# Sixteen pad blocks: sixteen plain transfers of SyncE in place of sixteen indirect stores of GpSimd

## The chip, the cores and the metric

The kernel runs on one core of a Trainium2 chip (trn2). The metric is the device time of one execution in microseconds (us). The core has five engines with a queue of instructions each: TensorE (PE, matrix products), VectorE (DVE), ScalarE (ACT), GpSimd (POOL) and SyncE (SP, which here only starts transfers and waits). They meet through semaphores. Transfers go through 16 DMA engines that all queues share.

## The reference

The input `x` is 128 graphs of 128 nodes with 128 features (f32), `adj` the 128x128 integer adjacency of each graph, with values 0 and 1.

```python
x = x + gnn(layernorm(x), adj, a0..a3, bias)
x = x + ffn(layernorm(x), gate_w, gate_b, w1, w2, w3)

gnn: e_k = leaky(einsum('bid,bjd->bij', h * a_k, h)),  k = 0..3
     alpha = sigmoid(e_k where adj == k + 1, else -inf);  alpha @ h + bias
ffn: logits = x @ gate_w + gate_b;  top 2 of 16 experts, probabilities normalised over the two
     expert e: (silu(x @ w1[e]) * (x @ w2[e])) @ w3[e]      # 128 -> 256 -> 128
     sum of the two experts' outputs, weighted
```

## The kernel before, in words

**Two halves in one loop.** The graphs are taken in 32 groups of four (`GROUPS`, `GB`). For each group the first half computes the graph part, the second norm, the gate and the two chosen experts of each of its 512 tokens. GpSimd then scatters the group's 1024 rows (the normalised token, the number of the row that its output goes to, and the weight: `ROW` = 130 floats, 520 bytes) into the DRAM tensor `xs` ("dispatched"), in eight indirect stores of 128 rows (steps D0 to D3, line 442). Each expert has its own area in `xs`; `run` (in SBUF) holds the next free row of each. The second half takes `xs` in tiles of 128 rows of one expert: SyncE loads a tile into one of 16 buffers `xg` (lines 378 to 380), TensorE transposes it and makes the three products, and GpSimd scatters the 128 output rows to the DRAM tensor `y` ("expert_rows") with one indirect store (line 457), four tiles behind. There are 271 tiles, 0 to 270.

**The list of tiles.** Which tile comes next depends on the data. After each group VectorE (steps SLOT, LIST, LISTB) appends to `tiles` the tiles that have become full; after the last group it appends the last 38, partly filled ones among them. SyncE reads the row number of each tile from `tiles` into a register (`value_load`) and TensorE its expert.

**The pads.** In a partly filled tile the rows behind the last dispatched one must be harmless. After the last group each expert therefore gets 128 rows of zeros (`padx`, 16 blocks of 128 x 130) stored from its next free row on; the block's field of the output row points to rows of `y` that nobody reads. VectorE makes the row numbers (step PADS, lines 997 to 1001: `padx`'s field and `pslot` = `run` + partition number, both signalled by `s_padi`), and GpSimd makes 16 indirect stores (lines 445 to 451), each adding 16 to `s_pads`.

**What sets the order.** `ORDER` is written by hand. It has eight tile slots ("F", 0) to ("F", 7), and the steps of the first half stand between them, each with a number: how many positions it lags. Position p handles tiles 8(p - 6) to 8(p - 6) + 7, so position 34 has tiles 224 to 231 and position 35 begins with tile 232. PADS has lag 3 and stands before ("F", 2): the last group (31) is padded in position 34, on GpSimd behind the last dispatch (D3) and ahead of the output store of tile 222. Every engine runs its own share of the same order. SyncE runs ahead of TensorE as far as its waits let it: at the first tile of each position it waits for the list (line 370) and for the dispatches (lines 372 and 374), and at position 35, which is tile 232, for all pads as well:

```python
if isinstance(s, int) and u == GROUPS + 3:      # line 375
    sp.wait_ge(s_pads, 16 * E)
row = sp.value_load(tiles[0:1, 1, bass.ds(tile(s, c), 1)], ...)
wait(sp, s_y[c % YRING], 16 * lap(s, c - RING, YRING))
sp.dma_start(xg[c % RING][:, :], xs[bass.ds(row * P, P), :])...
```

**The early sums.** The output is x1 plus the two rows of `y` of each token, group by group. From tile 232 on, 20 of the 32 groups may already be summed beside the tiles (`early_load`, lines 312 to 330). SyncE waits once for the stores of tiles 0 to 223 (line 328) and then loads one group of `y` (512 KB) behind every second tile. VectorE adds, ScalarE stores the group to the output. The other 12 groups follow behind the last tile.

Of the kernel before, what the change touches and what calls it, by code (L numbers as in the profile page):

```python
# [6 lines left out]
G, P, D = 128, 128, 128  # L7
E, HID = 16, 256
KINDS = 4
GB = 4  # L10
GROUPS = G // GB
# [6 lines left out]
DUMMY = E * CAP  # L18
# [9 lines left out]
LIST = TILES + LAST  # L28
# [4 lines left out]
EARLY = 20  # L33
COVER = 27
# [12 lines left out]
def build(nc, x, adj, a0, a1, a2, a3, bias, gate_w, gate_b, w12d, w3d, out):  # L47
# [3 lines left out]
    with ExitStack() as ctx:  # L51
        def sb(name, shape, dt=F32):
            return ctx.enter_context(nc.sbuf_tensor(name, shape, dt))
# [47 lines left out]
        padx = sb("padx", [P, E, ROW])  # L101
        padi = sb("padi", [P, E], I32)
        padi2 = sb("padi2", [P, E], I32)
        pslot = sb("pslot", [P, E], U32)

        part = sb("part", [P, E + 1])
        full = [sb(f"full{b}", [P, E + 1]) for b in range(2)]
# [94 lines left out]
        def wait(eng, s, count):  # L202

            if not isinstance(count, int) or count > 0:
                eng.wait_ge(s, count)
# [6 lines left out]
        def bc(ap, shape):  # L212
# [14 lines left out]

        ALL = 1000
        ORDER = [("F", 0), ("T1", 0), ("LISTB", 3), ("X1", 1), ("MIX", ALL), ("NY", 1), ("LOG", 2), ("EVA", 0), ("D2", 3),
                 ("F", 1), ("LOAD", 0), ("E0", 0), ("EVB", 0), ("NB", 1), ("MIX", 8), ("D3", 3), ("PADS", 3),  # L230
                 ("F", 2), ("E1", 0), ("EVC", 0), ("LG", 2), ("RA", 2), ("CP0", 0), ("MIX", ALL), ("HX", 2),
                 ("F", 3), ("E2", 0), ("CP1", 0), ("MIX", ALL), ("H2A", 1),
                 ("F", 4), ("E3", 0), ("PREF", 2), ("CP2", 0), ("MIX", ALL), ("GT", 2), ("H2B", 1), ("ADJ", -1),
                 ("F", 5), ("CP3", 0), ("SLOT", 2), ("MIX", ALL), ("H1A", -1),
                 ("F", 6), ("T2", 1), ("LIST", 2), ("MIX", ALL), ("MASK", -1), ("TANH", 0), ("D0", 2),
                 ("F", 7), ("OUT", 0), ("LROW", 2), ("NX", -2), ("MIX", ALL), ("H2T", 1), ("H1B", -1), ("D1", 2)]

        FIRST_ORDER = [step for step in ORDER if step[0] != "F"]
# [47 lines left out]
        SO = 5  # L286
# [9 lines left out]
        @block.sync  # L296
        def _(sp):
            def load_x(u, b):
                sp.dma_start(xall[:, bass.ds(u * (GB * D), GB * D)].rearrange("p (g d) -> p g d", g=GB),
                             x[:, bass.ds(u * GB, GB), :]).then_inc(s_x[b], 16)  # L300

            def load_adj(u, b):
                sp.dma_start(adji[b][:, :].rearrange("p (g d) -> p g d", g=GB),
                             adj[:, bass.ds(u * GB, GB), :]).then_inc(s_adj[b], 16)

            held = []
            y_g = y[0:2 * TOKENS, :].rearrange("(u p r) d -> p u (r d)", p=P, r=2 * GB)

            def load_y(g, r):
                sp.dma_start(yin[r].rearrange("p g c d -> p (g c d)"), y_g[:, bass.ds(g, 1), :].rearrange("p u r -> p (u r)")).then_inc(s_yin[r], 16)  # L310

            def early_load(q):

                if q == FIRST_SUM:

                    sp.wait_ge(s_e, KINDS * GROUPS)
                    sp.wait_ge(s_tanh, GROUPS)
                    sp.wait_ge(s_go, GROUPS)
                    sp.wait_ge(s_lg, GROUPS)
                    sp.wait_ge(s_early, 4)  # L320
                    held.append(sp.value_load(early[0:1, 0:1], min_val=0, max_val=1))
                g, odd = divmod(q - FIRST_SUM, 2)
                if 0 <= g < EARLY and not odd:
                    with sp.If(held[0] == 1):
                        if g == 0:

                            for r in range(YRING):
                                sp.wait_ge(s_y[r], 16 * (TPG * (COVER + 1) // YRING))
                        if g >= 4:
                            sp.wait_ge(s_a2, g - 3)  # L330
                        load_y(g, g % 4)

            load_x(0, 0)
            load_adj(0, 0)
            sp.dma_start(acol[:, 0:1], a0).then_inc(s_small, 16)
            sp.dma_start(acol[:, 1:2], a1).then_inc(s_small, 16)
            sp.dma_start(acol[:, 2:3], a2).then_inc(s_small, 16)
            sp.dma_start(acol[:, 3:4], a3).then_inc(s_small, 16)
            sp.dma_start(biasr[:, :], bias.rearrange("(a d) -> a d", a=1).to_broadcast([P, D])).then_inc(s_small, 16)
            sp.dma_start(gbr[:, :], gate_b.rearrange("(a d) -> a d", a=1).to_broadcast([P, E])).then_inc(s_small, 16)  # L340
            sp.dma_start(gw[:, :], gate_w).then_inc(s_small, 16)
            load_x(1, 1)
            load_adj(1, 1)
            sp.wait_ge(s_x[0], 16)
            load_x(2, 0)
            sp.dma_start(w12[:, :], w12d).then_inc(s_w, 16)
            sp.dma_start(w3s[:, :], w3d).then_inc(s_w, 16)

            sp.wait_ge(s_pad0, 1)
            sp.dma_start(xs[DUMMY:DUMMY + E * P, :].rearrange("(e p) r -> p e r", p=P), padx[:, :, :]).then_inc(s_dummy, 16)  # L350
            sp.wait_ge(s_dummy, 16)

            def body(step, s, b, c):
                u = s * 2 + b
                if step == "LOAD":
                    if not (isinstance(s, int) and u + 2 >= GROUPS):

                        wait(sp, s_adjb, u + 1)
                        apart(sp)
                        load_adj(u + 2, b)  # L360
                    if not (isinstance(s, int) and u + 3 >= GROUPS):

                        wait(sp, s_x[1 - b], (s + b) * 16 + 16)
                        apart(sp)
                        load_x(u + 3, 1 - b)
                if step == "F" and has(s, c):
                    if (c + TPG * LAG) % TPG == 0:

                        if not (isinstance(s, int) and u - 3 > GROUPS):
                            wait(sp, s_list, u - 3)  # L370
                            apart(sp)
                            wait(sp, s_d0[b], (s - 1) * (GB * 16))
                            apart(sp)
                            wait(sp, s_d1[b], (s - 1) * (GB * 16))
                        if isinstance(s, int) and u == GROUPS + 3:
                            sp.wait_ge(s_pads, 16 * E)

                    row = sp.value_load(tiles[0:1, 1, bass.ds(tile(s, c), 1)], min_val=0, max_val=XS_ROWS // P - 1)
                    wait(sp, s_y[c % YRING], 16 * lap(s, c - RING, YRING))
                    sp.dma_start(xg[c % RING][:, :], xs[bass.ds(row * P, P), :]).then_inc(s_xg[c % RING], 16)  # L380
                if step == "F" and isinstance(s, int):
                    early_load(tile(s, c))

            program(sp, body)


            for r in range(YRING):
                last = max(t for t in range(TILES) if t % YRING == r)
                sp.wait_ge(s_y[r], 16 * (last // YRING + 1))
            with sp.If(held[0] == 0):  # L390
                for r in range(4):
                    load_y(r, r)
                with sp.Fori(1, EARLY // 4) as t:
                    for r in range(4):
                        sp.wait_ge(s_a2, t * 4 + (r - 3))
                        load_y(t * 4 + r, r)
            with sp.Fori(EARLY // 4, GROUPS // 4) as t:
                for r in range(4):
                    sp.wait_ge(s_a2, t * 4 + (r - 3))
                    load_y(t * 4 + r, r)  # L400
# [3 lines left out]
        def _(pool):  # L404
# [28 lines left out]
            def body(step, s, b, c):  # L433
                u = s * 2 + b
                if step in ("D0", "D1", "D2", "D3"):
# [5 lines left out]
                    for n in range(2 * int(step[1]), 2 * int(step[1]) + 2):  # L441
                        nc.gpsimd.indirect_dma_start(  # L442
                            out=xs[:, :], out_offset=bass.IndirectOffsetOnAxis(ap=slot[b][:, n:n + 1], axis=0),
                            in_=hx[b][:, n * ROW:(n + 1) * ROW], in_offset=None).then_inc((s_d0 if n < GB else s_d1)[b], 16)
                if step == "PADS" and isinstance(s, int) and u == GROUPS - 1:

                    pool.wait_ge(s_padi, 2)
                    for e in range(E):
                        nc.gpsimd.indirect_dma_start(  # L449
                            out=xs[:, :], out_offset=bass.IndirectOffsetOnAxis(ap=pslot[:, e:e + 1], axis=0),  # L450
                            in_=padx[:, e, :], in_offset=None).then_inc(s_pads, 16)
                if step == "F" and has(s, c - DEPTH):

                    o = c - DEPTH
# [275 lines left out]
        def _(dve):  # L730
# [236 lines left out]
            def body(step, s, b, c):  # L967
# [22 lines left out]
                    chains.append(select(s, b, int(step[2])))  # L990
                if step == "LIST":
                    chains.append(append(u, b, isinstance(s, int) and u == GROUPS - 1))
                if step == "PADS" and isinstance(s, int) and u == COVER:
                    decide(u)
                if step == "LISTB":
                    chains.append(append_rows(u, isinstance(s, int) and u == GROUPS - 1))
                if step == "PADS" and isinstance(s, int) and u == GROUPS - 1:

                    dve.wait_ge(s_dummy, 16)
                    v.tensor_copy(padx[:, :, D:D + 1].bitcast(U32), padi2[:, :]).then_inc(s_padi, 1)  # L1000
                    v.tensor_scalar(pslot[:, :], run[:, 0:E], iop[:, 0:1], None, ALU.add).then_inc(s_padi, 1)
                if step == "MASK":
                    wait(dve, s_adjb, u + 1)
                    wait(dve, s_sel, u * KINDS)
# [88 lines left out]
```

## Time and profile before

| | us |
|---|---|
| median of 3 runs | 831.06 |
| fastest and slowest run | 830.33, 832.76 |
| profiled execution, its own time | 824.37 |
| its span in the profile | 822.6 |
| TensorE busy | 718.4 (87%) |
| VectorE busy | 587.2 (71%) |
| ScalarE busy | 590.2 (72%) |
| GpSimd busy | 546.7 (66%) |

The span is what the profiled times below count in; 1.8 us of the profiled execution lie around it. SP has no busy share, as starting a transfer and reading a register are not counted as work, but its instructions are in the trace (SPq). Busy shares are means over the whole span; the change concerns one stretch of it.

### The profile page before, as it was taken

How to read it: one execution, taken by the hardware profiler on the slowest of the kernel's cores; microseconds unless marked ns; L12 is line 12 of the kernel's file. 1: busy time of each engine (PE TensorE's matmuls, PEld its weight loads, DVE VectorE, ACT ScalarE, POOL GpSimd, SP SyncE). 2: the span in 40 equal slices, each digit the busy share in tenths (PEclk: the TensorE clock that was granted, in tenths of full speed). 3: DMA queues.
4: the chain of work that ended last, by engine and by line, in shares of the span. 5: the costliest groups of instructions: out<-in, count | busy, mean ns of one | idle time of the engine just before them, and what ended most of it. 6: DMA issues, size and time to landing. Idle time of an engine off the chain costs nothing.

```text
span 822.6 us, 24018 instructions
## 1 busy us (share of the span) xinstructions
PE 718.4 (87%) x5035; PEld 564.2 (69%) x5068; DVE 587.2 (71%) x2840; ACT 590.2 (72%) x1426; POOL 546.7 (66%) x564
## 2 busy tenths in 40 slices
PE   5787799999999999999999999999999794199930
PEld 4687777778777777777777777777777463166620
DVE  6688888787878787878787878788877441055636
ACT  3566588888888888888888888888886553067720
POOL 2034557777777777777777777777777777757630
PEclk9899999999999999999999999999999887599975
DMA  8612233333333333333333333333222222399958
GB/s 293 211 47 85 70 105 95 104 99 105 105 103 103 103 103 103 103 103 103 103 103 103 103 103 103 103 106 93 81 75 80 78 79 66 89 295 320 304 183 353
DMA packets 78258, 104.10 MB, mean 127 GB/s; under 512 B 16000, under 2 KB 52864, under 8 KB 77936
## 3 DMA queue, kind: packets, MB, share of 16 engines
q1 hardware_dynamic: 56208, 59.06, 25.7%
q0 software_dynamic: 17376, 35.90, 12.1%
q10 hardware_dynamic: 4608, 8.39, 2.7%
q8 instruction: 26, 0.43, 0.2%
q14 instruction: 40, 0.33, 0.1%
HBM read 57.97 MB, written 45.32 MB: 126 GB/s over the span
## 4 chain that ended last, share of the span: by engine, by line
PE 67%; POOL 9%; issue 8%; DMA 4%; DVE 3%; SPq 0%; ACT 0%; DVEq 0%; POOLq 0%; ACTq 0%
PE bH L585 24%; PE bO L596 12%; PE bE L489 12%; PE bXH L577 6%; POOL expert_rows L457 4%; PE bXH L573 4%; PE bE L501 3%; PE bR L517 3%; POOL dispatched L442 3%; DMA al_h2T<-expert_rows 2%; POOL dispatched L449 2%; PE bE L509 1%; PE bT L477 1%; DMA xg<-dispatched 1%; DMA dispatched<-hx,slot 1%
## 5 line engine op out<-in xcount | busy, mean ns | idle before, releaser
L442 POOL DMA_INDIRECT dispatched<-hx,slot x256 | 249.9, 976 | 139.5 <-issue 86.1
L457 POOL DMA_INDIRECT expert_rows<-yo,xg x271 | 275.9, 1018 | 100.3 <-issue 78.8
L585 PE MATMUL bH<-w,xh 128*128 x542 | 282.0, 602 | 3.0 <-issue 2.3
L596 PEld LDWEIGHTS bO<-w3s,xh 128*128 128x128 f32 x1084 | 162.6, 192 | 139.5 <-issue 137.8
L1017 DVE TENSOR_TENSOR hid<-sl,bH 128x256 f32<-128x256 f32 x271 | 112.1, 414 | 140.8 <-ACT sl L700 128.0
L696 ACT ACTIVATE xh<-bXH 128x384 f32<-128x384 f32 (+1 forms) x274 | 131.9, 482 | 53.6 <-PE bXH L577 44.6
L596 PE MATMUL bO<-w3s,xh 128*128 x1084 | 168.0, 278 | 2.6 <-ACT yo L704 1.5
L700 ACT ACTIVATE sl<-bH 128x256 f32<-128x256 f32 x271 | 103.4, 382 | 69.5 <-PE bH L585 63.9
L489 PE MATMUL bE<-sc,hT 128*128 128x128 f32 x1024 | 139.9, 281 | 1.3 <-ACT sc L624 1.0
L489 PEld LDWEIGHTS bE<-sc,hT 128*128 128x128 f32 x1024 | 127.7, 196 | 3.6 <-ACT sc L624 2.4
L704 ACT ACTIVATE yo<-bO,xg 128x128 f32<-128x128 f32 x271 | 99.5, 367 | 23.2 <-PE bO L596 9.8
L573 PE MATMUL bXH<-ident,xg 128*128 128x128 f32 x271 | 77.9, 287 | 35.8 <-DMA xg<-dispatched 34.4
L577 PE MATMUL bXH<-ident,hid 128*128 128x128 f32 x542 | 104.9, 276 | 0.0
L858 DVE COPY_PREDICATED sel_lk<-mask,bE 128x512 f32<-128x512 uint16 x96 | 70.2, 731 | 38.2 <-PE bE L489 37.7
L585 PEld LDWEIGHTS bH<-w,xh 128*128 128x128 f32 x542 | 82.6, 193 | 6.8 <-issue 6.8
L624 ACT ACTIVATE sc<-bT,acol 128x512 f32<-128x512 f32 x128 | 82.6, 685 | 0.0
L577 PEld LDWEIGHTS bXH<-ident,hid 128*128 128x128 f32 x542 | 67.7, 142 | 1.2
L628 ACT ACTIVATE hx<-xall,nmr,rs 128x128 f32 (+1 forms) x128 | 55.6, 484 | 16.3 <-DVE nmr L792 13.0
L573 PEld LDWEIGHTS bXH<-ident,xg 128*128 128x128 f32 x271 | 40.9, 151 | 38.0 <-issue 34.0
L749 DVE BATCH_NORM_STATS2 st<-xall 128x6 f32 (+1 forms) x256 | 55.3, 275 | 5.0 <-DMA xall<-in_x 4.7
L628 ACT ACTIVATE hN<-xall,nmr,rs 128x128 f32 (+1 forms) x128 | 55.9, 491 | 2.7 <-DVE nmr L792 2.7
L501 PE MATMUL bE<-hN,al_h2T 128*128 128x128 f32 x256 | 35.3, 282 | 12.3 <-ACT al_h2T L676 11.0
(110 smaller groups left out, 883.9 us busy)
## 6 DMA issues: line engine op xcount, KB each, us to landing
xg<-dispatched SPq DMA_DIRECT2D x271, 65.0 KB
xall<-in_x SPq DMA_DIRECT2D x32, 256.0 KB
adji<-in_adj_t SPq DMA_DIRECT2D x32, 256.0 KB
sc<-expert_rows SPq DMA_DIRECT2D x16, 512.0 KB, 5.6
out_x<-xall ACTq DMA_DIRECT2D x32, 256.0 KB
expert_rows<-yo,xg POOLq DMA_INDIRECT x271, 2.2
w<-in_w SPq DMA_DIRECT2D x1, 4096.0 KB, 15.3
dispatched<-hx,slot POOLq DMA_INDIRECT x256, 2.3
```

Source lines behind the costliest of these rows:

```text
L442: nc.gpsimd.indirect_dma_start(out=xs[:, :], out_offset=bass.IndirectOffsetOnAxis(ap=slot[b][:, n:n + 1], axis=0), in_=hx[b][:, n * ROW:(n ...
L457: nc.gpsimd.indirect_dma_start(out=y[:, :], out_offset=bass.IndirectOffsetOnAxis(ap=xg[o % RING][:, D:D + 1].bitcast(U32), axis=0), in_=yo ...
L489: last = nc.tensor.matmul(bE[:, k % 2, g * P:(g + 1) * P], hT[:, g * P:(g + 1) * P], sc[:, k, g * P:(g + 1) * P], start=True, stop=True)
L573: last = nc.tensor.transpose(bXH[:, 0:P], xg[x_ % RING][:, 0:D], ident[:, :])
L577: last = nc.tensor.transpose(bXH[:, (1 + h) * P:(2 + h) * P], hid[t_ % 2][:, h * P:(h + 1) * P], ident[:, :])
L585: nc.tensor.matmul(bH[h_ % 2][:, :], xh[h_ % 2][:, 0:P], w12[:, bass.ds(e * (2 * HID), 2 * HID)], start=True, stop=True).then_inc(s_hp, 1)
L596: last = nc.tensor.matmul(bO[:, 0:D], xh[(c - 1) % 2][:, (1 + h) * P:(2 + h) * P], w3s[:, bass.ds(e * (2 * D) + h * D, D)], start=(h == 0) ...
L628: return nc.scalar.activation(into, xall[:, bass.ds(u * (GB * D) + g * D, D)], ACT.Identity, bias=nmr[:, n:n + 1], scale=rs[:, n:n + 1])
L696: nc.scalar.activation(xh[c % 2][:, lo:hi], bXH[:, lo:hi], ACT.Copy).then_inc(s_xh, 1)
L700: nc.scalar.activation(sl[h_ % 2][:, :], bH[h_ % 2][:, 0:HID], ACT.Silu).then_inc(s_sl, 1)
L704: nc.scalar.activation(yo[o_ % YRING][:, :], bO[:, 0:D], ACT.Copy, scale=xg[o_ % RING][:, D + 1:D + 2]).then_inc(s_yo, 1)
L1017: v.tensor_tensor(hid[h_ % 2][:, :], sl[h_ % 2][:, :], bH[h_ % 2][:, HID:2 * HID], ALU.mult).then_inc(s_hid, 1)
```

## The change

The row numbers of the 16 blocks are copied to one partition as integers (`pad_at`), one position earlier in the order (lag 2, ahead of ("F", 7) of position 33). SyncE reads each into a register and starts a plain transfer of the block, at the head of position 35 and ahead of its waits for the list and the dispatches. GpSimd's 16 indirect stores are gone. The decision on the early sums, which shared the step PADS, keeps its place under the name EARLY.

```diff
-        pslot = sb("pslot", [P, E], U32)
+        pad_at = sb("pad_at", [1, E], I32)
 ...
-                 ... ("D3", 3), ("PADS", 3),
+                 ... ("D3", 3), ("EARLY", 3),
 ...
-                 ("F", 6), ("T2", 1), ("LIST", 2), ("MIX", ALL), ("MASK", -1), ("TANH", 0), ("D0", 2),
+                 ("F", 6), ("T2", 1), ("LIST", 2), ("MIX", ALL), ("MASK", -1), ("TANH", 0), ("D0", 2), ("PADS", 2),
 ...
+            def store_pads():
+                sp.wait_ge(s_padi, 2)
+                for e in range(E):
+                    at = sp.value_load(pad_at[0:1, e:e + 1], min_val=0, max_val=DUMMY - P)
+                    sp.dma_start(xs[bass.ds(at, P), :], padx[:, e, :]).then_inc(s_pads, 16)
 ...
                     if (c + TPG * LAG) % TPG == 0:
+                        if isinstance(s, int) and u == GROUPS + 3:
+                            store_pads()
                         if not (isinstance(s, int) and u - 3 > GROUPS):
                             wait(sp, s_list, u - 3)
 ...
-                if step == "PADS" and isinstance(s, int) and u == GROUPS - 1:
-                    pool.wait_ge(s_padi, 2)
-                    for e in range(E):
-                        nc.gpsimd.indirect_dma_start(
-                            out=xs[:, :], out_offset=bass.IndirectOffsetOnAxis(ap=pslot[:, e:e + 1], axis=0),
-                            in_=padx[:, e, :], in_offset=None).then_inc(s_pads, 16)
 ...
-                if step == "PADS" and isinstance(s, int) and u == COVER:
+                if step == "EARLY" and isinstance(s, int) and u == COVER:
                     decide(u)
 ...
                     v.tensor_copy(padx[:, :, D:D + 1].bitcast(U32), padi2[:, :]).then_inc(s_padi, 1)
-                    v.tensor_scalar(pslot[:, :], run[:, 0:E], iop[:, 0:1], None, ALU.add).then_inc(s_padi, 1)
+                    wait(dve, s_so, u * SO + SO)
+                    v.tensor_copy(pad_at[:, :], run[0:1, 0:E]).then_inc(s_padi, 1)
```

## Rows read from the trace of the kernel before

**Rows 1.** Stretches: length, busy time (instructions) of each engine, clock, DMA share, GB/s

```profile
680.00:690.00 10.00, 8.19 (x46) 5.59 (x44) 2.52 (x6) 6.38 (x17) 7.56 (x9) 1.00 0.22 69
690.00:700.00 10.00, 0.00 (x0) 0.00 (x0) 0.00 (x0) 0.00 (x0) 7.56 (x9) 0.52 0.15 50
700.00:710.00 10.00, 0.00 (x0) 0.00 (x0) 0.00 (x0) 0.00 (x0) 7.56 (x9) 0.50 0.15 50
710.00:720.00 10.00, 3.72 (x13) 2.56 (x14) 0.42 (x1) 1.24 (x3) 7.21 (x8) 0.61 0.48 137
720.00:730.00 10.00, 10.00 (x55) 6.78 (x55) 5.07 (x11) 7.19 (x18) 5.97 (x6) 1.00 0.93 274
760.00:780.00 20.00, 20.00 (x110) 13.60 (x109) 12.47 (x24) 14.61 (x36) 13.59 (x12) 1.00 0.97 313
```

**Rows 2.** Timeline of PE: start, us, line, operation, count, idle time before and releaser

```profile
687.59 0.61 PE L596 MATMUL bO<-w3s,xh 128*128 x4
715.00 0.45 PE L573 MATMUL bXH<-ident,xg 128*128 128x128 f32 x1 [26.80 <-DMA xg<-dispatched]
719.45 0.30 PE L573 MATMUL bXH<-ident,xg 128*128 128x128 f32 x1 [1.28 <-DMA xg<-dispatched]
721.12 0.27 PE L573 MATMUL bXH<-ident,xg 128*128 128x128 f32 x1
```

**Rows 3.** Waits of SP's queue, 640 to 822 us: total, times, longest

```profile
SPq L376 <- DMA dispatched<-padx,pslot: 27.9, 1, 27.9
SPq L328 <- DMA expert_rows<-yo,xg: 0.8, 1, 0.8
```

**Rows 4.** Timeline of POOL, same columns as rows 2

```profile
689.49 0.97 POOL L442 DMA_INDIRECT dispatched<-hx,slot  x1 [0.30 <-issue]
690.76 0.97 POOL L449 DMA_INDIRECT dispatched<-padx,pslot  x1 [0.31 <-issue]
709.82 0.97 POOL L449 DMA_INDIRECT dispatched<-padx,pslot  x1 [0.30 <-issue]
711.10 0.96 POOL L457 DMA_INDIRECT expert_rows<-yo,xg  x1 [0.30 <-issue]
712.37 0.97 POOL L457 DMA_INDIRECT expert_rows<-yo,xg  x1 [0.30 <-issue]
```

**Rows 5.** The chain that ended last, in order of time, and transfers from issue to landing

```profile
712.37 2.68 DMA expert_rows<-yo,xg
716.25 3.06 DMA xg<-dispatched
dispatched<-hx,slot POOLq DMA_INDIRECT x256, 2.3
dispatched<-padx,pslot POOLq DMA_INDIRECT x16, 2.4
```

**Rows 6.** Timeline of SP's queue

```profile
653.33 1.43 SPq L380 DMA_DIRECT2D xg<-dispatched  x2
680.65 0.33 SPq L380 DMA_DIRECT2D xg<-dispatched  x1
712.92 0.33 SPq L380 DMA_DIRECT2D xg<-dispatched  x1
715.13 0.34 SPq L310 DMA_DIRECT2D sc<-expert_rows  x1
```

**Rows 7.** Lines 378 and 380 on SP: duration ns min/median/max; the first is the whole span

```profile
L378 SPq TENSOR_LOAD <-tiles x271: 262/269/1100, 95.1 to 774.3; - x136
L378 SPq TENSOR_LOAD <-tiles x1: 267/267/267, 653.7 to 653.7; - x1
L380 SPq DMA_DIRECT2D xg<-dispatched x24: 332/333/1027, 96.1 to 145.7; - x24
```

**Rows 8.** The tensor `padx`: its first store, and landing of all 17, min/median/max

```profile
L350 SPq DMA_DIRECT2D dispatched<-padx x1: 407/407/407, 10.3 to 10.3; - x1
DMA to landing us min/median/max: 2.3/2.4/20.5
```

**Rows 9.** Timeline of DVE

```profile
672.90 0.14 DVE L832 TENSOR_TENSOR tailf<-tailf,upto 1x1 f32<-1x1 f32 x1
676.93 0.23 DVE L1001 TENSOR_SCALAR pslot<-run,iop 128x16 uint32<-128x16 f32 x1
```

More of the change, by code:

```diff
@@ L229, in build @@
         ORDER = [("F", 0), ("T1", 0), ("LISTB", 3), ("X1", 1), ("MIX", ALL), ("NY", 1), ("LOG", 2), ("EVA", 0), ("D2", 3),
-                 ("F", 1), ("LOAD", 0), ("E0", 0), ("EVB", 0), ("NB", 1), ("MIX", 8), ("D3", 3), ("PADS", 3),
+                 ("F", 1), ("LOAD", 0), ("E0", 0), ("EVB", 0), ("NB", 1), ("MIX", 8), ("D3", 3), ("EARLY", 3),
                  ("F", 2), ("E1", 0), ("EVC", 0), ("LG", 2), ("RA", 2), ("CP0", 0), ("MIX", ALL), ("HX", 2),
```

## The prediction

> **What bounds the kernel now.** I read the page first, then the busy time by stretch, then TensorE's timeline around the hole that this showed, then SP's waits and timeline, and last GpSimd's. TensorE works nearly all the time up to 688 us, stands still from there to 715 us, works again at 10.00 us of 10 from 720 us on, and stops near 788 us, after which only sums and stores follow. The reader is to see in [rows 1] that between 690 and 710 us no engine but GpSimd does anything, and that the DMA engines are at 0.15. TensorE's timeline gives the hole: the last product begins at 687.59, the next transpose at 715.00, after 26.80 us of waiting for a tile load [rows 2]. That is tile 232, the first of position 35. SP's longest wait says why it was late: 27.9 us on line 376, for the pads [rows 3]. GpSimd's row shows those pads: it works without a pause, ends the last dispatch (started at 689.49) and starts 16 pad stores from 690.76 to 709.82 [rows 4], one each (709.82 - 690.76)/15 = 1.27 us. The last lands 2.3 us later [rows 8], at 712.1, SP goes on, and starts the load of tile 232 at 712.92 [rows 6], 0.8 us later, which is one reading of the list. It lands at 715.00, when TensorE begins. So the path here is POOL, its 16 stores, one landing, SP, one load, TensorE.
>
> **What the change removes.** The 16 stores held GpSimd for 16 x 1.27 = 20.3 us. Behind them, at 711.10 and 712.37, stood the output stores of tiles 222 and 223 [rows 4]: they move to 690.76 and 692.03. The last landed 2.68 us after its issue [rows 5], at 715.05, and SP stood 0.8 us for it [rows 3] between the load of tile 232 and the first load of `y` at 715.13 [rows 6]. This wait goes too: the landing will be at 692.03 + 2.68 = 694.7.
>
> **What is late next.** Tile 232 waits for three things: the list, the last dispatch and the pads. The list was complete at 673.0, as below. The last dispatch lands at 689.49 + 2.3 = 691.8 [rows 4, 5], unchanged, since GpSimd is paced by itself up to there. So if the pads cost nothing, SP would go on at 691.8 in place of 712.1: 20.3 us is the most that this wait can give.
>
> **What it adds on SP.** SP issued the load of tile 231 at 680.65 [rows 6] and then had nothing but waits. The pads come right there. Their row numbers are ready: VectorE ends the last group's list at 672.90 + 0.14 = 673.0 [rows 9], the two copies follow at once, and its wait for `run` has been met by then since the list was made from `run`. Each pad is a register load, some register arithmetic with a bounds check and one transfer: the same sequence as a tile load, whose addresses also are a register number times a row's bytes. The trace has that sequence without any wait: two loads from 653.33 on take 1.43 us, the second being 0.33 of it, so one comes 1.43 - 0.33 = 1.10 us after the other [rows 6]. Of this 0.267 are the register load [rows 7] and 0.33 the transfer's instruction. I take 1.10 us a pad. From the issue at 680.65, the 16th is issued at 680.65 + 16 x 1.10 = 698.25. Nothing queues behind these on SP but the load of tile 232, which needs them anyway.
>
> **Landing.** No plain store of a single block is in the trace. The nearest rows: GpSimd's stores of the same block land in 2.3 to 2.4 us [rows 5, 8], a tile load of the same 65 KB in 715.00 - 712.92 = 2.1 us [rows 2, 6]. I take 2.35, as it is a write to the same place; the last pad lands at 698.25 + 2.35 = 700.6. The queue must also keep up with one block in 1.10 us. The first store of `padx` carries all 16 blocks on SP's queue and lands after 20.5 us [rows 8], with the weights' loads ahead of it in the queue: at most 20.5/16 = 1.28 us a block. If that were the rate, the pads, the first issued at 681.75, would be down at 681.75 + 20.5 = 702.3, 1.7 us later. With engines at 0.15 busy there I don't expect it.
>
> **Both ends for one pad.** Below: the transfer's own instruction and the register load alone, 0.33 + 0.27 = 0.60 us, would make 680.65 + 9.6 + 2.1 = 692.4, nearly the 691.8 of the dispatch. Above: if each transfer's instruction took its longest in the trace, 1.027 in place of 0.333 [rows 7], a pad would take 1.79 us and the last be down at 711.6. I stay at 1.10, which is a measured whole sequence.
>
> **A rule that speaks against it.** The register load took 0.267 us in the row, and 0.269 in the median of 271, at most 1.100 [rows 7]. The Trainium skill, page DMA: Bandwidth & Descriptors, section Latency and other measured facts, puts the floor of such a load at about 600 ns. By that rule, an estimate, a pad would cost 1.10 + 0.33 = 1.43 us and the 16 some 5.3 us more than by the row. The trace of this kernel has it at less than half, and the measured row decides here.
>
> **Other edits at nothing.** VectorE loses the 0.23 us operation [rows 9] and gets a copy of 16 numbers in its place, both copies some 4 us earlier. They push one product with silu by about 0.3 us; the hole after 688 us absorbs that, and without the hole it would cost at most that 0.3 us. EARLY stands where PADS stood. GpSimd's output stores 222 to 227 finish by 699 us in place of 719; TensorE doesn't wait for them.
>
> **The sum.** SP goes on at 700.6 in place of 712.1: 11.5 us. The 0.8 us wait for the output store ahead of the first `y` load goes as well, and that load stands ahead of the load of tile 233 on SP (716.25, landing 3.06 us later [rows 5]; TensorE at 719.45 [rows 2]). So tile 233 starts 11.5 + 0.8 = 12.3 us earlier, at about 707.1. From there TensorE takes a tile in 721.12 - 719.45 = 1.67 us, nearly all of it busy [rows 1, 2], and what it, SP and the transfers do is the same sequence from the same start, so the whole rest moves. The clock doesn't change the sum: it read 0.50 of full (the lower level, 1.2 GHz) while TensorE idled, 0.61 in the restart and 1.00 (2.4 GHz) after [rows 1]; a hole of 15 us in place of 27 has the same restart. The profiled execution (span 822.6, own time 824.37) goes to 824.37 - 12.3 = 812.1. The median of the runs shown is 831.06, which is 6.7 above the profiled one; the saving is a stretch of waiting and I take it off unchanged: 831.06 - 12.3 = 818.8 us.
>
> **The rivals.**
> The pads are cheap and the dispatch is the bound. SP needs about 0.60 us a pad, and all are down when the last dispatch is, at 691.8 to 692.4. For it: half of the 1.10 us are gaps and register arithmetic that may be less for a fixed address. Against: the tile loads have the same parts, and none in the catch-up came faster. Gain about 20 us: 811 us. Chance 0.08.
> The register load is slow for this tensor or at this time. The pad takes 1.43 us and the last is down at 680.65 + 22.9 + 2.35 = 705.9, gain 6.2 + 0.8 = 7.0: 824.1 us. For it: single loads took up to 1.100. Against: the median of 271. Chance 0.10. It is the size that the rule of the skill above would give.
> The queue takes writes slowly, and each transfer's instruction is at its longest, 1.027: down at 711.6, gain 0.5 + 0.8 = 1.3: 829.8, no change. Chance 0.04.
> The other side: SP's transfers into DRAM at a register's address follow each other only when each has landed. Place: between the 16 transfers of `store_pads`. Price: 1.10 + 2.35 = 3.45 us a pad, the last down at 680.65 + 55.2 = 735.9, 23.8 us after 712.1, less the 0.8: 23.0 slower, 854 us. It is slower than before as soon as a pad costs over (712.1 + 0.8 - 2.35 - 680.65)/16 = 1.87 us. For it: no row of such a store. Against: tile loads at register addresses follow at 1.10 us though each needs about 2.1 to land, so the queue holds several. Chance 0.04.
> The change doesn't do what it says, if SP reached the pads late, being held by its ring of tile buffers: against it stands the issue of tile 231 at 680.65, from which I count. No chance of its own.
>
> **How the numbers follow.** The forecast, 818.8, has 0.74; by itself it spans 0.95 to 1.20 us a pad and landings of 2.1 to 2.6 us, so 816 to 821, and some more for the median of another set of runs, of which those before differ by 2.4 us. The range 814 to 824.5 takes in the slower register load and the queue at 1.28 us a block; left out are the cheap pads and the last two rivals, 0.16 together. A measurement of this kernel can tell about 0.3%, 2.5 us, from no change. Faster by more: 0.74 + 0.08 + 0.10 = 0.92. Within it: 0.04. Slower: 0.04.
>
> **What would show it.** Right: no pad stores on POOL, its output stores at 1.27 us from 690.8 on; 16 transfers out of `padx` on SP from about 681.8 to 698.3 at 1.10 us; SP's wait on the pads some 2.3 us long and ending near 700.6; TensorE's hole from 688 to about 703.5; tiles at the same pace behind it. The spacing of the 16 transfers decides between the forecast and all rivals. It would be wrong if that spacing were elsewhere, or if the rest behind tile 233 took longer than before.

## The result and the profile after

| | kernel before | changed kernel |
|---|---|---|
| median of this measurement, us | 830.69 (826.67 to 832.76, 4 runs) | 816.89 (816.03 to 817.83, 4 runs) |
| profiled execution: own time, span, us | 824.37, 822.6 | 817.32, 815.6 |

The ratio of the times is 0.984 with a 95% interval of 0.9801 to 0.9879, which lies wholly below 1: 13.8 us less between the medians, where 12.3 was forecast, and 816.9 us where 818.8 was. The two profiled executions differ by only 7.0 us of span. The rows say why. The kernel before, run 19 times more beside the first experiments, had a median of 828.78 us (823.21 to 835.42), so its profiled execution, at 824.37, was among its quick ones. (The ratios here and below are those of the record, with their intervals; in the experiments they differ by up to 0.3% from the quotient of the two medians.)

The busy time by stretch of the changed kernel (length, busy time and instructions of PE, PEld, DVE, ACT and POOL, granted clock, DMA share, GB/s) answers to [rows 1]:

```profile
680.00:690.00 10.00, 10.00 (x47) 6.62 (x47) 2.11 (x5) 6.05 (x15) 7.56 (x9) 0.88 0.40 116
690.00:700.00 10.00, 3.93 (x23) 2.71 (x21) 1.26 (x3) 3.16 (x8) 7.56 (x9) 0.80 0.35 110
700.00:710.00 10.00, 3.06 (x9) 1.99 (x9) 0.02 (x1) 0.88 (x2) 1.61 (x2) 0.51 0.36 112
710.00:720.00 10.00, 8.10 (x44) 5.42 (x43) 3.89 (x8) 5.65 (x14) 4.29 (x4) 1.00 0.85 235
```

The hole is still there, between 694 and 707 us, but no stretch of 10 us is empty of TensorE any more. Its timeline (start, length, line, operation, idle time before and its releaser) answers to [rows 2]:

```profile
693.32 0.61 PE L598 MATMUL bO<-w3s,xh 128*128 x4
706.95 0.45 PE L575 MATMUL bXH<-ident,xg 128*128 128x128 f32 x1 [13.01 <-DMA xg<-dispatched]
710.63 0.30 PE L575 MATMUL bXH<-ident,xg 128*128 128x128 f32 x1 [0.50 <-DMA xg<-dispatched]
```

Tile 232 waited 13.01 us in place of 26.80. SP's queue shows what fills the wait; these are its timeline, its two lines of the pads (duration ns min/median/max, first and last start), and its wait for them (total, times, longest), answering to [rows 6, 7, 3]:

```profile
676.38 8.59 SPq L389 DMA_DIRECT2D xg<-dispatched  x8
685.75 17.20 SPq L317 DMA_DIRECT2D dispatched<-padx  x16
705.08 0.36 SPq L389 DMA_DIRECT2D xg<-dispatched  x1
706.53 0.35 SPq L310 DMA_DIRECT2D sc<-expert_rows  x1
...
L316 SPq TENSOR_LOAD <-pad_at x16: 265/272/322, 685.0 to 701.9; - x16
L317 SPq DMA_DIRECT2D dispatched<-padx x16: 332/332/369, 685.8 to 702.6; - x16
...
SPq L385 <- DMA dispatched<-padx: 1.2, 1, 1.2
...
L385 SPq EVENT_SEMAPHORE  x1: 17/17/17, 704.3 to 704.3; - x1
```

The last load of a tile before the pads (231) was issued at 676.38 + 8.59 - 0.33 = 684.64, the first pad 1.11 us later, the 16th at 702.6; SP went on at 704.3, 1.7 us behind the 16th, having stood for the pads only 1.2 us of that. GpSimd's timeline, with [rows 4], has no pads: the output stores of tiles 222 and 223 follow the last dispatch at once.

```profile
693.32 0.97 POOL L451 DMA_INDIRECT dispatched<-hx,slot  x1 [0.30 <-issue]
694.59 0.97 POOL L459 DMA_INDIRECT expert_rows<-yo,xg  x1 [0.31 <-ACT yo L706]
695.86 0.97 POOL L459 DMA_INDIRECT expert_rows<-yo,xg  x1 [0.30 <-issue]
```

**Two clocks to read by.** The last dispatch started at 693.32 here and at 689.49 in the profile before: 3.83 us later. No changed instruction stands ahead of it on GpSimd. 2.22 us of it are there at the very first dispatch, 52.28 us before and 54.50 after, 640 us ahead of the pads:

```profile
54.50 1.13 POOL L451 DMA_INDIRECT dispatched<-hx,slot  x1 [48.27 <-DVEq L925]
```

The other 1.61 us came on the way from there to the last dispatch. Both parts scatter from execution to execution: in the ten profiles of this study the first dispatch starts at 50.05 to 55.09 us, and the last one 637.2 to 644.1 us behind it. The two profiles of kernels whose tile 232 waits for GpSimd's own pad stores have 637.2 and 639.4 us there, the eight others 638.4 to 644.1 us, which overlaps. So times in this stretch have to be taken from the last dispatch on. Counted so, tile 232 started 25.51 us behind it before (715.00 - 689.49) and 13.63 after; tile 233 29.96 before and 17.31 after. The difference at tile 233 is 12.65 us, against 12.3 forecast. Of it 3.83 went on the late dispatch, and from tile 233 to the end the profile after took 104.97 us against 103.15: 12.65 - 3.83 - 1.82 = 7.0, the difference of the spans. In the ten profiles the last of these stretches was 103.1 to 105.5 us, long or short with no regard to how the pads were stored, so I count it as scatter too. Most of the 1.82 us can be seen in the profile after (timelines of SP and PE): one start of a load of `y` took 1.58 us in place of 0.34, and behind it TensorE stood 1.41 us for a tile, a wait that the profile before does not have.

```profile
714.61 1.58 SPq L310 DMA_DIRECT2D al_h2T<-expert_rows  x1
...
717.13 0.30 PE L575 MATMUL bXH<-ident,xg 128*128 128x128 f32 x1 [1.41 <-DMA xg<-dispatched]
```

**Where the 12 us come from.** Counted from the last dispatch, SP went on at 712.1 - 689.49 = 22.6 us before and at 704.3 - 693.32 = 11.0 after. Of these 11.6 us only 15 x (1.27 - 1.12) = 2.2 come from the shorter step between pads and 0.6 from the quicker landing (1.7 in place of 2.3). The other 8.8 come from the start: the first pad was issued 1.27 us behind the last dispatch before (690.76), and 7.57 us ahead of it after (685.75). The new queue is worth more for being idle early than for being faster.

### The profile page after: what moved, and what is told of

Same layout as the page of the kernel before. It is cut to its first block, busy times and chain, and to the rows that moved or that the text cites. A ratio compares the mean times of both kernels' runs of the same rounds, so it can differ in the third digit from the quotient of the medians.

```text
span 815.6 us, 24100 instructions
## 1 busy us (share of the span) xinstructions
PE 717.4 (88%) x5035; PEld 563.6 (69%) x5068; DVE 586.8 (72%) x2840; ACT 591.0 (72%) x1426; POOL 533.5 (65%) x548
## 4 chain that ended last, share of the span: by engine, by line
PE 68%; issue 7%; DMA 5%; POOL 5%; DVE 4%; SPq 3%; ACT 1%; DVEq 0%; POOLq 0%; ACTq 0%
PE bH L587 24%; PE bO L598 12%; PE bE L491 12%; PE bXH L579 6%; PE bXH L575 4%; POOL expert_rows L459 3%; PE bR L519 3%; PE bE L503 3%; POOL dispatched L451 2%; DMA al_h2T<-expert_rows 2%; DMA xg<-dispatched 1%; PE bT L479 1%; DMA dispatched<-hx,slot 1%; PE bE L511 1%; SPq L316 1%
```

## The experiments

All eight kernels were timed against the kernel before. The first four ran in one set and the last four in another; the changed kernel was not timed in the second set, so what is said below of the last four against it compares across sets. The table takes the time from the start of the last dispatch to the start of TensorE's transpose of tiles 232 and 233; those of its rows on which the readings rest most stand with the experiments.

| kernel | median, us | last dispatch at | tile 232 after | tile 233 after |
|---|---|---|---|---|
| before | 828.8 and 828.0 (19 runs each) | 689.49 | 25.51 | 29.96 |
| changed, first measurement | 816.89 | 693.32 | 13.63 | 17.31 |
| changed again | 817.74 | 694.97 | 13.79 | 17.25 |
| four pads on ScalarE | 812.35 | 692.47 | 9.84 | 13.73 |
| every pad twice | 834.28 | 693.31 | 31.25 | 34.69 |
| GpSimd stores as well | 827.68 | 690.90 | 15.13 | 29.55 |
| earlier row numbers alone | 830.65 | 694.53 | 25.48 | 29.96 |
| all registers first | 819.85 | 696.23 | 15.39 | 19.08 |
| 16 more at fixed rows | 825.31 | 690.92 | 23.08 | 26.45 |
| six pads spread on ScalarE | 810.73 | 688.93 | 7.04 | 11.23 |

**The changed kernel again** (no edit).

> The changed kernel as it is, beside the others of this set. Its four runs gave 816.9 us, the kernel before 830.7, while the two profiled executions differ by only 7.0 us of span. Theory A (the two profiled executions entered the last stretch at different times: the last dispatch started at 689.49 us before and at 693.32 after, 3.8 us late by things that lie ahead of any changed instruction, and the change itself is worth some 12 to 13 us): 817 us again, with a ratio to the kernel before near 0.984. Theory B (the profiled pair is typical and the change is worth 7): the kernel before and this one 7 us apart, ratio near 0.991.

It gave 817.74 us (810.4 to 818.88), ratio 0.9836 (0.9767 to 0.9906), some 11 us under the 828.78 of the kernel before in the same set. The last dispatch on POOL, and the starts of tiles 232 and 233 on PE:

```profile
694.97 0.97 POOL L451 DMA_INDIRECT dispatched<-hx,slot  x1 [0.30 <-issue]
...
708.76 0.45 PE L575 MATMUL bXH<-ident,xg 128*128 128x128 f32 x1 [13.17 <-DMA xg<-dispatched]
712.22 0.31 PE L575 MATMUL bXH<-ident,xg 128*128 128x128 f32 x1 [0.23 <-DMA xg<-dispatched]
```

Theory A holds: the two timelines agree within 0.2 us at tile 232 and 0.1 at tile 233. Theory B's ratio of 0.991 lies just outside this interval, and clear of that of the first measurement (0.9801 to 0.9879).

**Four of the pads on ScalarE.**

```diff
-                for e in range(E):                    # SyncE
+                for e in range(12):
 ...
                 if step == "F":                       # ScalarE
+                    if isinstance(s, int) and u == GROUPS + 3 and (c + TPG * LAG) % TPG == 0:
+                        act.wait_ge(s_padi, 2)
+                        for e in range(12, E):
+                            at = act.value_load(pad_at[0:1, e:e + 1], min_val=0, max_val=DUMMY - P)
+                            act.dma_start(xs[bass.ds(at, P), :], padx[:, e, :]).then_inc(s_pads, 16)
```

> ScalarE's queue stores 4 of the 16 pads when it reaches tile 232, SyncE the other 12. Theory A (SP's row of 16 register loads and transfers at 1.12 us each is what tile 232 waits for, one to one): SP's last pad is issued 4 x 1.12 = 4.5 us earlier against its load of tile 231; ScalarE is free from tile 227's output on, starts its four about 1 us later and is done within 4.5 us, just behind SP; tile 232 some 3.9 us earlier, 813 us. Rival (the landing of the last pads or the DMA engines set the time, so that two queues win nothing): 817 us and transfers that land later. Rival (the last dispatch is next and near): at most 8 us could come, so it doesn't bind here.

It gave 812.35 us (811.26 to 815.64), ratio 0.9811 (0.9755 to 0.9867), and 5.4 us below the changed kernel of the same set. The timelines of SP, ScalarE, POOL and PE:

```profile
684.67 12.69 SPq L317 DMA_DIRECT2D dispatched<-padx  x12
700.32 0.36 SPq L389 DMA_DIRECT2D xg<-dispatched  x1
...
693.68 4.04 ACTq L695 DMA_DIRECT2D dispatched<-padx  x4
...
692.47 0.97 POOL L451 DMA_INDIRECT dispatched<-hx,slot  x1 [0.30 <-issue]
...
702.31 0.44 PE L575 MATMUL bXH<-ident,xg 128*128 128x128 f32 x1 [9.58 <-DMA xg<-dispatched]
706.20 0.45 PE L575 MATMUL bXH<-ident,xg 128*128 128x128 f32 x1 [0.46 <-DMA xg<-dispatched]
```

SP's twelve end at 697.4, ScalarE's four at 697.7, and tile 232 comes 3.9 us earlier against the last dispatch than in the changed kernel (9.84 and 13.79). That is the forecast size on the timeline, 3.9 us. The number of pads in SP's row sets the time of tile 232; neither the landing nor the DMA engines did.

**Every pad twice.** The second 16 have a register load each, of numbers made once at the start, and tile 232 waits for all 32.

```diff
+                for e in range(E):
+                    at = sp.value_load(end_at[0:1, e:e + 1], min_val=0, max_val=DUMMY - P)
+                    sp.dma_start(xs[bass.ds(at, P), :], padx[:, e, :]).then_inc(s_pads, 16)
```

> SyncE does 32 register loads and stores in place of 16; the second 16 go to the last 128 rows of each expert's area, which no tile reads. Theory A (SP's issue is the path): 16 x 1.12 = 18 us later, 835 us. Rival (SP's pads lie beside other work, and the gain came from GpSimd being freed of its 16 stores): 817 us, unchanged. Rival (the queue or the engines can't take more than some number of stores at once): spacing above 1.12 us in the second half, over 835 us.

It gave 834.28 us (828.48 to 836.66), ratio 1.006 (1.0028 to 1.0092): slower than the kernel before. SP's and PE's timelines:

```profile
685.59 17.42 SPq L319 DMA_DIRECT2D dispatched<-padx  x16
703.77 16.66 SPq L322 DMA_DIRECT2D dispatched<-padx  x16
722.61 0.36 SPq L394 DMA_DIRECT2D xg<-dispatched  x1
...
724.56 0.45 PE L581 MATMUL bXH<-ident,xg 128*128 128x128 f32 x1 [30.32 <-DMA xg<-dispatched]
```

The second 16 keep a spacing of (16.66 - 0.33)/15 = 1.09 us, tile 232 comes 31.25 - 13.79 = 17.5 us later, and the median is 16.5 us higher. Sixteen more of these on SP cost their full length. It also marks how near the change is to losing: its gain of some 12 us is eleven pads.

**GpSimd stores as well.** SyncE's pads are as in the changed kernel; GpSimd makes 16 stores of its own at the old place, for which nothing waits but the end.

```diff
+                if step == "EARLY" and isinstance(s, int) and u == GROUPS - 1:
+                    pool.wait_ge(s_padi, 2)
+                    for e in range(E):
+                        nc.gpsimd.indirect_dma_start(
+                            out=xs[:, :], out_offset=bass.IndirectOffsetOnAxis(ap=aside[:, e:e + 1].bitcast(U32), axis=0),
+                            in_=padx[:, e, :], in_offset=None).then_inc(s_early_out, 16)
```

> The changed kernel with SyncE's pads as they are, and GpSimd also makes its 16 indirect stores at the old place, to the last 128 rows of each expert's area, which no tile reads. Nothing waits for them but the end. Theory A (two paths ran side by side through the 16 stores: the wait for the pads at tile 232, and the output stores of tiles 222 and 223 behind them, for which SP waits ahead of the first load of y and so ahead of tile 233): tile 232 comes as in the changed kernel, but tile 233 waits for the output store of tile 223, 20.3 us later than in the changed kernel, and comes some 12.5 us later: 829 us, nearly the kernel before. Rival (only the wait for the pads mattered, GpSimd's time is free): 817 us.

It gave 827.68 us (823.51 to 831.96), ratio 0.9991 (0.9956 to 1.0027): the whole gain is gone. PE's timeline, SP's wait (total, times, longest), then SP's and GpSimd's timelines:

```profile
706.03 0.45 PE L586 MATMUL bXH<-ident,xg 128*128 128x128 f32 x1 [15.80 <-DMA xg<-dispatched]
720.45 0.45 PE L586 MATMUL bXH<-ident,xg 128*128 128x128 f32 x1 [11.09 <-DMA xg<-dispatched]
...
SPq L337 <- DMA expert_rows<-yo,xg: 10.8, 2, 9.6
...
716.09 0.35 SPq L312 DMA_DIRECT2D sc<-expert_rows  x1
...
690.90 0.97 POOL L454 DMA_INDIRECT dispatched<-hx,slot  x1 [0.30 <-issue]
692.17 0.97 POOL L461 DMA_INDIRECT dispatched<-padx,aside  x1 [0.30 <-issue]
713.78 0.97 POOL L469 DMA_INDIRECT expert_rows<-yo,xg  x1 [0.30 <-issue]
```

Tile 232 is early (15.13 us behind the last dispatch), and tile 233 is where it was in the kernel before (29.55 against 29.96). The store of tile 223 starts at 713.78; 2.3 us later, at 716.09, SP, which stood for it at line 337, issues the first load of `y`, with the load of tile 233 queued behind. Tile 232 was forecast as in the changed kernel and came 1.3 us later (15.13 against 13.79). So the kernel before had two paths of nearly equal length through GpSimd's 16 stores, one over the pads' landing and one over the output store of tile 223. The profile before shows the second as a wait of 0.8 us [rows 3].

**Earlier row numbers alone.** The kernel before, with VectorE's step at lag 2 and GpSimd's stores in place.

```diff
-                 ... ("D3", 3), ("PADS", 3),
+                 ... ("D3", 3), ("EARLY", 3),
 ...
-                 ... ("TANH", 0), ("D0", 2),
+                 ... ("TANH", 0), ("D0", 2), ("PADS", 2),
```

> The kernel before, with one part of the change alone: VectorE makes the pads' row numbers one position earlier (lag 2, ahead of the seventh slot), GpSimd stores the pads where it did. Theory A (this part does nothing by itself): as the kernel before, 829 us, ratio 1.000 within some 0.4%. Rival (the earlier numbers let the pads start earlier): GpSimd works without a pause up to its pads, so at most nothing; 817 us if the rival were right.

It gave 830.65 us (825.23 to 837.83), ratio 1.0024 (0.9989 to 1.0059): no change that can be told. VectorE writes `pslot` here and not `pad_at`; the place and the added wait are those of the change. Its timelines of DVE, POOL and PE:

```profile
678.11 0.22 DVE L1002 TENSOR_SCALAR pslot<-run,iop 128x16 uint32<-128x16 f32 x1
...
694.53 0.97 POOL L442 DMA_INDIRECT dispatched<-hx,slot  x1 [0.30 <-issue]
695.80 0.97 POOL L449 DMA_INDIRECT dispatched<-padx,pslot  x1 [0.30 <-issue]
...
720.01 0.45 PE L573 MATMUL bXH<-ident,xg 128*128 128x128 f32 x1 [26.27 <-DMA xg<-dispatched]
```

The numbers are ready 17 us ahead of their first use (in the kernel before they already were 13.6 us ahead [rows 9, 4]), and tile 232 comes 25.48 us behind the last dispatch, as before (25.51). It also shows a late last dispatch, 694.53, in a kernel whose GpSimd row is that of the kernel before.

**All registers first.** SyncE reads 16 registers and then starts 16 transfers.

```diff
-                for e in range(E):
-                    at = sp.value_load(pad_at[0:1, e:e + 1], min_val=0, max_val=DUMMY - P)
-                    sp.dma_start(xs[bass.ds(at, P), :], padx[:, e, :]).then_inc(s_pads, 16)
+                for e0 in range(0, E, 16):
+                    ats = [sp.value_load(pad_at[0:1, e:e + 1], min_val=0, max_val=DUMMY - P) for e in range(e0, e0 + 16)]
+                    for i, at in enumerate(ats):
+                        sp.dma_start(xs[bass.ds(at, P), :], padx[:, e0 + i, :]).then_inc(s_pads, 16)
```

> The changed kernel, but SyncE first reads all 16 row numbers into 16 registers and then starts the 16 transfers. Theory A (a pad costs the sum of the instructions of SP, which do one after another whatever their order): register loads at about 0.65 us each, transfers at about 0.47 us each, together 16 x 1.12 = 18 us; 817 us. Rival (the 1.12 us hold a wait of the transfer for the register just read, or of the register load for the transfer just started, which the new order hides): 16 pads in under 14 us, 813 us or less.

It gave 819.85 us (813.28 to 821.21), ratio 0.9892 (0.9835 to 0.995). The register loads and the transfers of the pads, what the transfers of `padx` took to landing (the longest is the store at the start of the kernel), the end of the wait for them, then the last dispatch and tile 232:

```profile
L316 SPq TENSOR_LOAD <-pad_at x16: 261/268/411, 687.4 to 696.0; - x16
L318 SPq DMA_DIRECT2D dispatched<-padx x16: 332/332/827, 696.7 to 705.3; - x16
...
DMA to landing us min/median/max: 1.7/3.8/21.8
...
L386 SPq EVENT_SEMAPHORE  x1: 17/17/17, 708.9 to 708.9; - x1
...
696.23 0.97 POOL L452 DMA_INDIRECT dispatched<-hx,slot  x1 [0.30 <-issue]
...
711.62 0.45 PE L576 MATMUL bXH<-ident,xg 128*128 128x128 f32 x1 [13.83 <-DMA xg<-dispatched]
```

Register loads come 0.57 us apart ((696.0 - 687.4)/15) and transfers as well ((705.3 - 696.7)/15); the last pad is issued 705.3 - 687.4 = 17.9 us behind the first register load, against 702.6 - 685.0 = 17.6 us in the changed kernel. So no time is hidden or won in the issue, as theory A said, and the rival falls. But A's 817 us, the time of the changed kernel, is not met in the rows either: with the transfers so close the last lands 708.9 - 705.3 = 3.6 us after its issue, not 1.7. From the first issue to the last landing the 16 take 12.2 us, 0.76 us a block. Tile 232 comes 1.6 us later than in the changed kernel. So the register loads between the transfers are not lost time altogether: while they run, earlier blocks land.

**Sixteen more at fixed rows.** Behind its 16 pads SyncE starts 16 more transfers, whose addresses are fixed in the program; tile 232 waits for all 32.

```diff
+                for e in range(E):
+                    sp.dma_start(xs[e * CAP + TOKENS:(e + 1) * CAP, :], padx[:, e, :]).then_inc(s_pads, 16)
```

> As the kernel with 32 pad stores, but the second 16, to the last 128 rows of each expert's area, have fixed addresses and so no register load. It measures what of the 1.12 us is the register's. Theory A (the first transfers of the kernel before, at fixed addresses, followed each other at 0.47 us): the second 16 take 16 x 0.47 = 7.5 us, 817.2 + 7.5 = 825 us. Rival (the queue takes a block of 128 rows no faster than about one in 1.1 us, and the register loads hide beside it): 18 us, 835 us.

It gave 825.31 us (823.42 to 829.43), ratio 0.9978 (0.9951 to 1.0004). The added transfers, the end of the wait, and PE:

```profile
L319 SPq DMA_DIRECT2D dispatched<-padx x16: 431/432/433, 700.6 to 707.7; - x16
...
L387 SPq EVENT_SEMAPHORE  x1: 17/17/17, 711.2 to 711.2; - x1
...
714.00 0.45 PE L577 MATMUL bXH<-ident,xg 128*128 128x128 f32 x1 [24.02 <-DMA xg<-dispatched]
```

The spacing is (707.7 - 700.6)/15 = 0.47 us, as theory A said, and the last lands 3.5 us after its issue, as in the kernel above. Tile 232 comes 23.08 - 13.79 = 9.3 us later than in the changed kernel: 7.5 of issue and 1.8 of later landing, which theory A had left out; that the median still met its 825 us is within the scatter of a few us. So of the 1.12 us of a pad some 0.65 are the price of taking its row number from memory, register load and arithmetic together.

**Six pads spread on ScalarE.** SyncE stores ten; ScalarE stores one ahead of its work in each of the slots 2 to 7 of position 34.

```diff
+                    slot_ = (c + TPG * LAG) % TPG
+                    if isinstance(s, int) and u == GROUPS + 2 and slot_ >= 2:
+                        e = 10 + slot_ - 2
+                        if slot_ == 2:
+                            act.wait_ge(s_padi, 2)
+                        at = act.value_load(pad_at[0:1, e:e + 1], min_val=0, max_val=DUMMY - P)
+                        act.dma_start(xs[bass.ds(at, P), :], padx[:, e, :]).then_inc(s_pads, 16)
```

> SyncE stores 10 pads, ScalarE six, one ahead of its work in each of the slots 2 to 7 of position 34, where SyncE would otherwise be the only one to have room. Theory A (SP's row is the path until ScalarE's or the last dispatch's landing takes over): SP's last pad 2 x 1.12 = 2.2 us earlier than with four on ScalarE in one row. ScalarE's six cost the tiles 226 to 231 up to 1.1 us each, but TensorE has 9.6 us of waiting behind tile 231 to lose there: 810 us. Rival (the delay of ScalarE reaches GpSimd's row through the output stores, and with it the last dispatch): 813 us or more.

It gave 810.73 us (807.0 to 814.44), ratio 0.9823 (0.9777 to 0.9869), the lowest median of all, though against the kernel before of its own set the ratio is no better than that of four pads on ScalarE (0.9811). SP's, PE's and POOL's timelines:

```profile
681.11 10.67 SPq L317 DMA_DIRECT2D dispatched<-padx  x10
693.95 0.36 SPq L389 DMA_DIRECT2D xg<-dispatched  x1
...
695.97 0.44 PE L575 MATMUL bXH<-ident,xg 128*128 128x128 f32 x1 [6.43 <-DMA xg<-dispatched]
...
688.93 0.96 POOL L451 DMA_INDIRECT dispatched<-hx,slot  x1 [0.30 <-issue]
```

Tile 232 comes 7.04 us behind the last dispatch, 2.8 earlier than with four pads in one row. The last dispatch itself was not held up. Against four on ScalarE the medians differ by 1.6 us, which their spreads of 4 and 7 us don't separate; that the timeline moved is shown, that the time did is not. Little is left here: the last dispatch lands near 691.2, and SP went on at 693.2.

## Why the prediction was right, and where a term missed

- **The path.** POOL, its 16 stores, the landing, SP, tile 232: held. The rows of the kernel before were those of a quick execution, but the stretch behind the last dispatch was the same in another one (25.48 and 29.96 us in the kernel with earlier row numbers).
- **A pad at 1.10 us.** Measured: (702.6 - 685.75)/15 = 1.12. The sequence of a tile load was the right row. The register load took 0.272 us in the median, against 0.267 in the row. The Trainium skill, page DMA: Bandwidth & Descriptors, section Latency and other measured facts, gives a floor of about 600 ns for it; this trace does not agree, and even the step from one register load to the next, arithmetic included, was 0.57 us in the kernel that reads all registers first. The 32 pads gave 1.09 in the second half.
- **The start of the pads**, behind the load of tile 231 at 684.64: 1.11 us later, as forecast. This head start is most of the gain.
- **The last dispatch unchanged.** Not so in this profile: it started 3.83 us later, as worked out above, and with it the forecast's times on the span's clock (pads from 681.8 to 698.3, TensorE's hole until 703.5) all came late: 685.75 to 702.6, and 706.95. Only their distances held.
- **Landing at 2.35 us.** Missed by 0.65: 704.3 - 702.6 = 1.7. SP's wait, forecast at 2.3 us, was 1.2. The forecast had taken GpSimd's indirect stores of the same block as the nearest row. With 16 x 1.12 in place of 16 x 1.10 it makes 684.64 + 17.9 + 1.7 = 704.3, where the forecast's terms give 684.64 + 17.6 + 2.35 = 704.6. That the sum came within 0.3 us is in part luck: the two misses, 0.3 in the spacing and 0.65 in the landing, have opposite signs.
- **The wait for the output store, 0.8 us.** Gone: 706.53 - 705.08 = 1.45 us between the load of tile 232 and that of `y`, against 2.21 before. The forecast counted this path only as 0.8 us on top; the kernel with GpSimd's stores kept shows that it was a second wall, which alone would have kept the gain at nothing.
- **VectorE's edit at nothing.** Held for its place in the order: ratio 1.0024 (0.9989 to 1.0059).
- **The rest moves as it is.** 12.65 us at tile 233; behind it 103.1 to 105.5 us in ten profiles, with the restart at the lower clock, 1.2 GHz, in each (the granted clock reads 0.51 in the stretch 700 to 710 after, and 0.50 to 0.61 in those from 700 to 720 before; the transpose of tile 232 takes 0.44 to 0.45 us in all ten, against 0.27 at 2.4 GHz). Of those 2 us, what the profile after shows stands above; the other profiles were not searched for theirs.
- **The base.** The forecast took its 12.3 us off the median of the runs shown, 831.06. The 19 runs of the same kernel in each later set had 828.8 and 828.0. From 828.8 the sum would be 816.5. That the medians of the first pair lie 13.8 us apart, and those of the second 11.0, agrees with 12 of change and some 2 of where the few runs fell; the runs do not show this split. Why executions differ at the first dispatch and between it and the last stays open.
- **The rivals.** The slow register load, the slow queue and the serial transfers fell with the spacing of 1.12 us. The cheap pads didn't come, but the last experiment shows how much lay there: 6.6 us at tile 232.

## What to carry to other kernels

When one engine's row of equal instructions stands on the path, moving it to a queue that only waits at that time is worth the difference of the times at which the two rows end. Here the earlier start gave most of it and the shorter step little. The price of one piece could be read from a like sequence in the trace, register load and arithmetic included. Look also for what else stands behind the moved row: here the output stores did, and without freeing them the early pads gained 0.4 us at tile 233 and nothing that the runs can tell. When the new row is the path in turn, share it between two queues.

## What the runs showed of the hardware

A plain transfer of one 128 x 520 byte block to DRAM was issued every 0.47 us at fixed addresses and every 1.12 us with its row number read from SBUF. Issued every 1.12 us the last landed after 1.7 us, faster than GpSimd's indirect stores of the same block (2.3 to 2.4 us [rows 5, 8]); issued every 0.47 to 0.57 us it landed after 3.5 to 3.6 us, so close issue was partly given back in the landing. Executions of the same kernel varied by 12 us (823.2 to 835.4 in 19 runs), about as much as the change was worth.
